# GpSimd's subtraction of logits weights put behind VectorE's normalisation in three attention steps

## The edit

In steps 1 to 3, GpSimd waits ahead of L459 until VectorE's normalisation of the same step (L387, the increment of `xn_ok` number b + 4) is done. All instructions and their order on each engine stay as they are.

```diff
                 pool.wait_ge(phi_in, 80)
+                pool.wait_ge(xn_ok, b + 4)
                 i = b
                 rows = slice(0, 128 if i < PIECES // KC else 127)
                 part = slice(i * KC * E // PIECES % E, i * KC * E // PIECES % E + KC * E // PIECES)
```

## The program it belongs to

```python
h = _L0_tok_ref(x, W, b)                       # patches @ W.T + b
h = jnp.concatenate([h, txt], axis=1)
h = h + _L0_attn_ref(_layernorm(h), Wq, Wk, Wv, Wo)
h = h + _L0_ffn_ref(_layernorm(h), phi_w, phi_b, expert_w, expert_b)

# in _L0_ffn_ref
logits = (jnp.einsum('tzd,ed->tze', x, phi_w) + phi_b).reshape(t, z, n, p)
D = jax.nn.softmax(logits, axis=3)
C = jax.nn.softmax(logits, axis=2)
X_tilde = jnp.einsum('tznp,tzd->npd', D, x)
...
Y = jnp.einsum('tznp,npH->tzH', C, Y_tilde)
```

## The kernel as it stood

| | before |
|---|---|
| median of 3 runs | 920.22 us |
| lowest to highest | 918.56 to 920.5 us |
| the profiled execution | 918.96 us, span 917.3 us |
| granted TensorE clock | 0.995 of full speed |
| TensorE busy | 891.7 us (97%) |
| VectorE busy | 727.3 us (79%) |
| GpSimd busy | 534.7 us (58%) |
| ScalarE busy | 498.3 us (54%) |
| chain that ended last, by engine | PE 87%, POOL 4%, DVE 3%, issue 2% |

### Its profile

The page is one execution under the profiler, slowest core; times in us unless marked ns, Lnnn a source line. Parts: engine busy times, 40 slices in busy tenths (PEclk is TensorE's granted clock), DMA queues, the critical chain, the costliest instruction groups (busy, mean ns, idle before and its releaser), DMA issues.

```text
span 917.3 us, 21763 instructions
## 1 busy us (share of the span) xinstructions
PE 891.7 (97%) x7668; PEld 743.9 (81%) x7668; DVE 727.3 (79%) x1085; ACT 498.3 (54%) x801; POOL 534.7 (58%) x518
## 2 busy tenths in 40 slices
PE   8989999999998989999999999999999999999997
PEld 7777888888886667888888888888888758888885
DVE  3588877877876889999999999999998865555552
ACT  1256555555554477666676666766665563333331
POOL 1286222333321489999999999999999661100000
PEclk9999999999999989999999999999999999999999
DMA  8601111111111254523323232231336997777750
GB/s 254 213 28 46 44 41 44 41 45 44 44 48 37 54 121 155 150 69 88 87 70 103 59 95 79 75 104 54 102 116 213 379 359 241 231 236 231 238 181 19
DMA packets 99926, 110.99 MB, mean 121 GB/s; under 512 B 12216, under 2 KB 91156, under 8 KB 93860
## 3 DMA queue, kind: packets, MB, share of 16 engines
q1 hardware_dynamic: 97760, 106.23, 37.9%
q0 software_dynamic: 1376, 3.70, 1.1%
q10 hardware_dynamic: 740, 0.41, 0.2%
HBM read 72.06 MB, written 38.21 MB: 120 GB/s over the span
## 4 chain that ended last, share of the span: by engine, by line
PE 87%; POOL 4%; DVE 3%; issue 2%; DMA 1%; ACT 1%; DVEq 1%; SPq 0%; POOLq 0%; ACTq 0%
PE slots_p_sum L1493 21%; PE slots_logits L1525 15%; PE slots_p_turn L1635 11%; PE slots_p_turn L1643 6%; PE slots_p_turn L1478 5%; PE attend_p_qk L592 5%; PE attend_p_row L592 5%; PE attend_p_k L584 3%; PE attend_p_score L564 3%; PE attend_p_score L573 3%; PE embed_acc L148 2%; PE attend_p_q L633 2%; PE slots_logits L1604 2%; PE attend_p_qk L601 1%; PE attend_p_k L579 1%
## 5 line engine op out<-in xcount | busy, mean ns | idle before, releaser
L1493 PE MATMUL slots_p_sum<-slots_x,slots_disp 128*128 128x256 f32 (+1 forms) x928 | 209.9, 383 | 2.9 <-POOL slots_disp L1225 2.3
L1493 PEld LDWEIGHTS slots_p_sum<-slots_x,slots_disp 128*128 128x128 f32 (+1 forms) x928 | 174.5, 191 | 28.6 <-POOL slots_disp L1225 3.5
L470 POOL TENSOR_TENSOR attend_stack<-attend_rope_a,attend_rope_b 113x128 f32<-113x128 f32 x128 | 54.6, 458 | 169.0 <-DVE attend_rope_b L402 169.0
L1220 POOL TENSOR_TENSOR slots_comb<-slots_comb,slots_cmax 128x1024 f32<-128x1024 f32 x56 | 107.9, 1945 | 6.5 <-DVE slots_cmax L1002 5.2
L1635 PE MATMUL slots_p_turn<-slots_y_parts,slots_hi 128*128 128x512 f32 (+1 forms) x464 | 111.0, 391 | 0.0
L1271 POOL DMA_DIRECT2D out<-slots_o x29 | 15.9, 547 | 143.5 <-DVE slots_o L1137 143.5
L1635 PEld LDWEIGHTS slots_p_turn<-slots_y_parts,slots_hi 128*128 128x128 f32 (+1 forms) x464 | 84.0, 186 | 18.0 <-DVE slots_lo L1151 0.4
L1225 POOL TENSOR_TENSOR slots_disp<-slots_disp,slots_dsum 128x2048 f32<-128x2048 f32 x27 | 98.5, 3648 | 0.0
L1232 POOL TENSOR_TENSOR slots_comb<-slots_comb,slots_csum 128x2048 f32<-128x2048 f32 x27 | 97.7, 3620 | 0.8 <-DVE slots_csum L979 0.8
L989 DVE TENSOR_TENSOR slots_disp<-slots_logits,slots_dmax 128x512 f32<-128x512 f32 x112 | 77.5, 692 | 4.1
L1525 PE MATMUL slots_logits<-phi_hi,slots_xt_hi 128*128 128x512 f32 x224 | 76.6, 423 | 0.0
(11 more groups left out here) (173 smaller groups left out, 1854.9 us busy)
## 6 DMA issues: line engine op xcount, KB each, us to landing
combine_t<-slots_ct SPq DMA_DIRECT2D x224, 128.0 KB, 2.4
slots_comb<-combine_t SPq DMA_DIRECT2D x14, 1024.0 KB, 5.6
slots_ct<-combine_t SPq DMA_DIRECT2D x14, 1024.0 KB, 5.6
slots_spare_w<-wexp SPq DMA_DIRECT2D x6, 1024.0 KB, 6.3
slots_disp<-wexp SPq DMA_DIRECT2D x6, 1024.0 KB, 8.3
expert_w<-wexp SPq DMA_DIRECT2D x4, 1024.0 KB, 10.7
h<-attend_h_out SPq DMA_DIRECT2D x32, 113.0 KB
slots_h_t<-h SPq DMA_DIRECT2D x28, 128.0 KB, 2.2
```

The costliest lines, as they stand in the source:

```text
L1220: nc.gpsimd.tensor_tensor(m, m, cmax[0:rows, shalf(i)].unsqueeze(2).broadcast_to([rows, SLOTS // 2, EXPERTS]), ALU.subtract).then_inc(csub ...
L1493: last = nc.tensor.matmul(p_sum[u % 2][:, i, :], disp[d][part].rearrange("p n s -> p (n s)")[:, 128 * block:128 * block + 128], x[d][part] ...
```

## A guess before measuring

The prediction took TensorE's chain of waits to bound the kernel from the attention steps to the end. Gains of 2 x 1.23 us (steps 2 and 3) and 0.5 us (step 1) made 3.0 us, giving 917.2 us, from 915.7 to 918.7.

## Measured

The kernel needs nearly the same time, 0.39% less.

The changed kernel took 916.61 us (median of 9 runs, 914.92 to 918.17), beside 920.22 us for the kernel before in the same runs. The ratio is 0.9961, with a 95% interval of 0.995 to 0.9972, so the change gained 3.6 us (2.6 to 4.6). The profiled execution took 915.14 us, with a span of 913.5 us.

The account below looks back on a forecast made before the run.

Parts of the forecast that it names:

- The normalisation is held by GpSimd's work in SBUF: Attention steps 1 to 3: VectorE's L387 is held while GpSimd's L459 runs, 2.62 us at 59.28 against 0.41 later.
- The low-part subtraction L450: After the change L387 is held only until L450 ends at 59.41, so it ends near 59.8, over 2 us earlier.
- The moved subtraction: L459, now behind L387, ends at about 62.2 us, just before GpSimd's rotary sums; a few tenths may be lost.
- The other side: Moved L459 holds VectorE's statistics and rotary products; rotary sums start some 0.8 us later per step, 922.6 us; slower: chance 0.02.
- The sum, 2 x 1.23 + 0.5 us: Total gain over attention steps 1 to 3: 1.23 us each in steps 2 and 3, 0.5 in step 1, 3.0 us.
- The 1.23 us: Gain claimed for each of steps 2 and 3, from TensorE's L633 starts: 9.30 us with L459, 8.07 without.
- Step 1, put at 0.5: Gain claimed for step 1: 0.5 us, as TensorE idled only 0.22 us before L673, whose first result came tenths late.
- All of it arrives at the end: The whole 3.0 us should reach the kernel's time, since TensorE carries the chain from there to the end.

## Afterwards

### Why the prediction was right, and 0.6 us short

The forecast was 917.2 us, a gain of 3.0 us; the kernel took 916.6 us, and the gain was 3.6 us (2.6 to 4.6). The times alone do not tell 3.0 from 3.6; the traces do, below. The main cause: in three steps of the attention stage (a step is one batch) VectorE's normalisation of 113 x 256 values stood still until a subtraction of GpSimd ended, 2.2 to 2.6 us in place of 0.4, and TensorE waited behind it. The new wait lets the normalisation go first. As far as the runs can tell, all of the gain is this: with the subtraction cut to one column in its old place the kernel took 916.9 us (ratio to the kernel before 0.9955), and with the whole subtraction in its old place and the normalisation in a form that is not held it took 917.8 us (ratio 0.9959, 0.9937 to 0.998), where the change gave 0.9961.

Point by point:

- *The normalisation is held by GpSimd's work in SBUF, and would take about 0.4 us without.* Right. The instruction's own rows over the whole kernel show it, before and then after (least, median and largest ns of 32).

```profile
L387 DVE TENSOR_SCALAR attend_xn<-attend_h_in,attend_mv,attend_rstd x32: 404/405/2619, 13.5 to 270.8; 113x256 f32<-113x256 f32 x32
```

```profile
L387 DVE TENSOR_SCALAR attend_xn<-attend_h_in,attend_mv,attend_rstd x32: 403/405/412, 13.1 to 266.9; 113x256 f32<-113x256 f32 x32
```

It is a stop and not a slower run. With a second subtraction put in front of the first, the normalisation of one step began with 1.12 us of a GpSimd instruction left and took 1.28 us; with a whole one ahead it took 2.62. In the six held cases of the two kernels (before, and with the second subtraction) its end lies 0.14 to 0.16 us behind the end of the GpSimd instruction. The Trainium skill, SBUF — State Buffer, section Who interferes with whom, says that of a VectorE instruction in a 2-port mode and one of GpSimd the first to issue gets the shared pair of ports for the whole instruction, and the other "fully blocks"; these numbers agree. The same section ranks the two by order of issue. The order of starts in the profile does not show who wins. In the kernel before, the normalisation starts 0.09 us ahead of the subtraction (59.28 and 59.37) and was the one that waited; with a second input from SBUF it started 0.08 us ahead (59.77 and 59.85) and went first. In both cases the GpSimd instruction ahead of the two ran on for 0.13 us, so that does not decide it either. What does is not shown.

- *The low-part subtraction L450 would hold the normalisation only for its last tenths.* It held it for nothing that can be seen: in step 2 it ended at 58.15 us, and the normalisation began at 58.12 and took 0.40. A larger overlap was free too. In the kernel before, one step behind those of the change, no long instruction stood behind L450; the normalisation began 0.12 us before L450's end (75.63 + 2.36 = 77.99) and took its usual time:

```profile
75.63 2.36 POOL L450 TENSOR_TENSOR phi_lo<-attend_phi_raw,phi_hi 128x1024 fp32r<-128x1024 f32 x1
...
77.87 0.40 DVE L387 TENSOR_SCALAR attend_xn<-attend_h_in,attend_mv,attend_rstd 113x256 f32<-113x256 f32 x1
```

An estimate from these rows: a held normalisation ends about 0.15 us behind the end of GpSimd's instruction and takes 0.40 us alone, so about its first 0.25 us do not depend on GpSimd. By that the last 0.13 us of L450 cost the kernel before nothing in step 2, and the whole hold was the subtraction's.

- *The moved subtraction ends just before the rotary sums are due and may cost a few tenths.* In step 2 it ended at 61.07 us, before VectorE's rotary products were ready at 61.13, and the sums began at 61.21. That it cost nothing is borne out by leaving the subtraction out, which gained no more than can be told from moving it (ratios 0.9955, 0.9939 to 0.9972, and 0.9961, 0.995 to 0.9972).

- *The other side: VectorE's statistics and rotary products would be held in their turn.* They were not. Beside the moved subtraction the statistics took 0.42 us and the first rotary product 0.69, as anywhere else. So the statistics, and the rotary products with one of their two inputs in PSUM, run freely beside GpSimd; the normalisation, which reads and writes 113 x 256 values in SBUF, does not, unless it takes the form that also writes row sums (0.53 us each time).

- *The sum, 2 x 1.23 + 0.5 us.* This is where the 0.6 us lie. The mechanism was right, and this term was too small. The 1.23 us came from comparing a held step, 9.30 us, with the next, 8.07 us, taken as a clean one; a step is read here from one start of TensorE's transpose of the rotary sums to the next. It was not clean. A held normalisation also makes VectorE's rotary products late, which stand behind it, and with them GpSimd's sums: these began 0.60 us ahead of the transpose behind a held normalisation (63.89 and 64.49), and 0.89 us ahead behind a free one (80.97 and 81.86). TensorE's transpose of those sums then waited in its middle. These are two rows of the kernel before, TensorE's and its weight load's, at the start of step 3:

```profile
64.49 0.74 PE L633 MATMUL attend_p_q<-ident,attend_stack 113*128 113x113 f32 x4
64.81 0.20 PEld L633 LDWEIGHTS attend_p_q<-ident,attend_stack 113*128 113x128 f32 x2 [0.15 <-POOL attend_stack L470]
```

In the chain that transpose is 0.74 us long behind a held normalisation and 0.54 us behind a free one. The 8.07 us carried the last of these. Truly clean steps of the changed kernel are 7.87 us. So steps 2 and 3 gave back 1.41 and 1.44 us (9.29 - 7.88 and 9.30 - 7.86), and the step behind them, which the forecast had at nothing, gave 0.20 (8.07 - 7.87). Step 1, put at 0.5, gave 0.53: from the transpose of the maxima to that of the rotary sums the chain took 55.20 - 48.55 = 6.65 us before and 54.23 - 48.11 = 6.12 after. Together 3.6 us in this pair of traces, as much as the measured gain. The kernel with a second SBUF input in the normalisation, where one of three normalisations went free (one execution, with its trace), shows the same leftover: its step behind a held one took 8.07 us, not 7.87.

- *All of it arrives at the end.* Right, within a few tenths. At 48 us the changed kernel was 0.44 us ahead in this pair of traces, from before the change acts; two steps behind the last that the change touches it was 4.0 us ahead (85.84 for 89.84), and its span ends 3.8 us earlier.

### What to carry to other kernels

When one instruction takes several times its usual length, look at what another engine ran over it, and at where its end falls: an end that keeps a fixed distance from the other's end, here 0.15 us, is a stop. A wait that orders the two cost nothing here, because the held-back subtraction had slack. Put the short instruction that others wait for ahead of the long one that nobody waits for, or give it a form that is not held. And when a gain is read as a bad period less a good one, check that the good one does not begin with the last of the damage.

### What was new of the hardware

- A held VectorE instruction gets in at the end of the GpSimd instruction that holds it, even when GpSimd has its next one ready: in the kernel with two subtractions in a row it ended 0.15 us behind the first.
- Which of two instructions that start at almost the same time goes first is not told by their starts in the profile. Where the plain normalisation began 0.13 us before the end of one GpSimd instruction (59.67 against 57.44 + 2.36 = 59.80) and 0.09 us ahead of the next, the next went first, and it waited a whole one more. In the form with a second SBUF input, with 0.13 us and 0.08 us, the normalisation went first. Where no long instruction followed, it began 0.12 us before the end of one and was not held at all (0.40 us).
- The normalisation that also writes row sums took 0.53 us, against 0.40, and 0.08 us for reading the accumulator, and was not held in any of its three steps. Where a fast form meets a busy GpSimd, the slower form can be the better one: it was 2.1 us shorter than the held one (0.53 for 2.62), and its steps took 7.9 us in place of 9.3.
- The hold goes both ways: when the two-input normalisation got ahead, GpSimd's subtraction took 2.65 us in place of about 2.4.
